# Order of gathers and grams in a DLRM tower: the last two tiles gathered in two parts in turn, wider lookups, 12 fields of the last tile on VectorE

### Which function is being tuned?

```python
e = jnp.stack([tbl_0[ids[:, 0]], ..., tbl_49[ids[:, 49]]], axis=1)      # 512 x 50 x 16
gram = jnp.einsum('bid,bjd->bij', e, e)
z = gram[:, I_IDX, J_IDX]                       # the 1225 pairs i < j
h = jnp.concatenate([z, dense_ctx], axis=1)     # 512 x 1241
h = jnp.maximum(h @ W_top1 + b_top1, 0.0)       # 512 wide
h = jnp.maximum(h @ W_top2 + b_top2, 0.0)       # 256 wide
y = h @ W_top3
```

### What does the change do?

The gathers come as early part (12 big fields) and late part (12) of a tile: both parts of tiles 0 and 1, then early 2, early 3, late 2, late 3. The grams of tiles 2 and 3 cover 38 fields. For tile 2 a further gram gives the later 12 columns (`gram_late`), and DMAs move it to `z`; for tile 3, dot products of 12 fields are computed on VectorE. Products of tile 3 stand among those of tile 2. The lookups are done in three groups of 10, 4 and 12 fields instead of six of 4 or 5, so that a compare is up to 1536 columns wide, and four PSUM banks in turn take their results instead of two; a tile's first compare stands ahead of the last sums of the tile before. `OUTS_ACT` gives ScalarE's share of the copies by step. The moves of `z` are eight instead of nine, shared by SyncE's and ScalarE's queues in every tile. Slots 5 to 10 hold the late pairs. Longer runs of removed lines are left out below, as they stand in the listing above.

```diff
-GROUP = 5
+GROUPS = [(0, 10), (10, 14), (14, 26)]
+GROUP = 12
+BANKS = [(0, 5), (5, 10), (10, 14), (14, 18), (18, 22), (22, 26)]
+GROUP_BANKS = [(0, 2), (2, 3), (3, 6)]
 PAIRS = [LO[s0] // 2 for s0, _ in GROUPS]
 PAIR_KINDS = sorted(set(PAIRS), reverse=True)
 PAIR_AT = [sum(PAIR_KINDS[:PAIR_KINDS.index(n)]) for n in PAIRS]
@@ -47,27 +51,28 @@
-LATE = 8
-EARLY = FIELDS - LATE
-EARLY_BIG = EARLY - NS
-DOTS_FROM = 2
-CHUNKS = [(0, 8), (8, 14), (14, 16)]
+EARLY = NS + 12
+LATE = FIELDS - EARLY
+EARLY_CHUNKS = [(0, 6), (6, 10), (10, 12)]
+LATE_CHUNKS = [(12, 20), (20, 24)]
+HALF = QUAD // HALVES
 SLOTS = 11
-LATE_SLOT = 7
-LATE_ROWS = FIELDS - 1
-MOVES = [(98, 13, 7, 4, 0, 10), (111, 9, 7, 3, 0, 7),
-         (0, 32, 0, 7, 0, 35), (32, 9, 0, 7, 32, 35), (41, 32, 0, 7, 0, 28), (73, 2, 0, 7, 32, 28),
-         (75, 27, 0, 7, 0, 21), (102, 20, 0, 7, 0, 14), (122, 6, 0, 7, 0, 0)]
-DENSE_AT, DENSE_SLOT = 111, 10
-SLOT_ROWS = [128] * 7 + [120] * 3 + [127]
-MOVERS = [(9, 0, 0), (5, 4, 0), (5, 4, 0), (4, 2, 3)]
-OH_RING = 8
+LATE_SLOT = 5
+LATE_AT = FIELDS - 2
+LATE_ROWS = LATE_AT + FIELDS - 1
+MOVES = [(97, 18, 5, 6, 0, 12), (0, 32, 0, 5, 0, 33), (37, 32, 0, 5, 0, 28), (69, 27, 0, 5, 0, 23),
+         (96, 22, 0, 5, 0, 18), (115, 11, 5, 6, 0, 6), (32, 5, 0, 5, 32, 33), (118, 5, 0, 5, 0, 1)]
+DENSE_AT, DENSE_ROWS, DENSE_SLOTS = 123, 4, 4
+SLOT_ROWS = [127] * 4 + [123] + [126] * 6
+SP_MOVES = [3, 4, 4, 4]
+OH_RING = 6
...
+        LATE_STEP = 2 * TILES
+        OUTS_ACT = [8, 8] + [4] * 6 + [8]
+        OUTS_DVE = [0, 0] + [4] * 6 + [0]
...
+        def look_bank(t, b):
+            n = (len(BANKS) * t + b) % 4
+            if n < 2:
+                return ps_look[n][:, :]
+            if t == LAST:
+                return ps_gram[n - 2][:, :]
+            return ps_h1[:, :, :].rearrange("p c n -> p (c n)") if n == 2 else ps_h2[:, :]
...
+        def filled_late(q, half):
+            return ps_gram[q][64 * half:64 * half + FIELDS, 0:HALF * LATE].rearrange("i (n j) -> i j n", n=HALF)
+        def samples_late(q, half):
+            at = QUAD * q + HALF * half
+            return gram[:, EARLY:FIELDS, at:at + HALF]
...
+            def late_move(t, k):
+                rows = LATE_AT + k
+                sp.dma_start(z[LATE_AT * k:LATE_AT * k + rows, t % 2, LATE_SLOT:SLOTS, :],
+                             gram[0:rows, EARLY + k:FIELDS:2, :]).then_inc(late_z_in[t], 16)
+            for t in range(2):
                 dense_to_z(t)
-                fill_z(t)
+                moves(t)
+                late_move(t, 0)
+                late_move(t, 1)
+            for t in range(2, TILES):
+                sp.wait_ge(layer1, 4 * (t - 1))
+                dense_to_z(t)
+                moves(t)
+            copied(LATE_STEP)
+            late_move(2, 0)
...
+            def early(t):
                 if t >= 2:
-                    pool.wait_ge(turned, len(CHUNKS) * (t - 1))
-                    pool.wait_ge(turned_late, t - 1)
-                for c, (k0, k1) in enumerate(CHUNKS):
+                    pool.wait_ge(turned, TURNED[t - 2])
+                for c, (k0, k1) in enumerate(EARLY_CHUNKS):
                     for k in range(k0, k1):
                         gather(t, k, rows_in[t][c])
...
+            def late(t):
+                for c, (k0, k1) in enumerate(LATE_CHUNKS):
+                    for k in range(k0, k1):
+                        gather(t, k, late_rows_in[t][c])
+            early(0)
+            late(0)
+            early(1)
+            late(1)
+            early(2)
+            early(LAST)
+            late(2)
+            for k in range(LATE):
+                gather(LAST, EARLY - NS + k, last_in[k])
...
+            def late_out():
+                act.wait_ge(gram_ok, LATE_STEP + 1)
+                for q in range(QUADS):
+                    for half in range(HALVES):
+                        act.activation(samples_late(q, half), filled_late(q, half), ACT.Copy).then_inc(gram_out_act, 1)
...
+            def last_to_z(s):
+                act.wait_ge(flipped, s + 1)
+                if s == 0:
+                    act.wait_ge(layer1, 4 * (LAST - 1))
+                act.activation(z[0:LATE_ROWS, LAST % 2, LATE_SLOT + s, :], ps_gram[s % QUADS][0:LATE_ROWS, 0:P],
+                               ACT.Copy).then_inc(late_z, 1)
...
             gram_out(0, 1)
+            moves(0)
             gram_out(1, 0)
             gram_out(1, 1)
             moves(1)
             relu1(0)
+            relu2(0)
             gram_out(2, 0)
-            relu2(0)
+            copy_y(0)
             gram_out(2, 1)
             moves(2)
-            copy_y(0)
             relu1(1)
+            gram_out(LAST, 0)
             relu2(1)
+            gram_out(LAST, 1)
+            moves(LAST)
             copy_y(1)
...
+            late_out()
+            late_move(2)
+            last_to_z(0)
+            last_to_z(1)
+            last_to_z(2)
             relu1(2)
+            last_to_z(3)
             relu2(2)
+            last_to_z(4)
             copy_y(2)
...
+            last_to_z(5)
+            relu1(LAST)
+            relu2(LAST)
+            copy_y(LAST)
...
+                dve.wait_ge(onehot_used, STEPS[len(GROUPS) * t + g + 1])
+                for b in range(*GROUP_BANKS[g]):
+                    s0, s1 = BANKS[b]
+                    rows = 2 * (s1 - s0)
+                    dve.tensor_reduce(pairs[:, s0:s1, :, :].rearrange("p f b d -> p (f b) d"),
+                                      look_bank(t, b)[:, 0:rows * PARTS].rearrange("p (r k d) -> p r d k", k=3, d=DIM),
+                                      axis=AX.X, op=ALU.add).then_inc(pairs_ok, 1)
...
+            def last_dots(k):
+                big = EARLY - NS + k
+                b = LAST % 2
+                dve.wait_ge(last_in[k], 16)
+                dve.tensor_tensor(prod[:, k % 2, 0:NS, :], emb_s[:, LAST, :, 0:DIM],
                                   emb_b[:, b, big:big + 1, 0:DIM].broadcast_to((P, NS, DIM)), ALU.mult
                                   ).then_inc(prod_ok, 1)
-                dve.tensor_tensor(prod[:, n % 2, NS:NS + big, :], emb_b[:, b, 0:big, 0:DIM],
+                dve.tensor_tensor(prod[:, k % 2, NS:NS + big, :], emb_b[:, b, 0:big, 0:DIM],
                                   emb_b[:, b, big:big + 1, 0:DIM].broadcast_to((P, big, DIM)), ALU.mult
                                   ).then_inc(prod_ok, 1)
-                dve.wait_ge(prod_ok, 2 * (n + 1))
-                if n == 0:
+                dve.wait_ge(prod_ok, 2 * (k + 1))
+                if k == 0:
                     dve.wait_ge(dots_zero, 1)
-                dve.tensor_reduce(dots[:, b, k // 2, k % 2, 0:NS + big], prod[:, n % 2, 0:NS + big, :],
+                at = LATE_AT * (k % 2)
+                dve.tensor_reduce(dots[:, k // 2, at:at + NS + big], prod[:, k % 2, 0:NS + big, :],
                                   axis=AX.X, op=ALU.add).then_inc(dots_ok, 1)
...
+            for g in range(len(BANKS)):
                 rest(g)
                 if g >= 1:
                     low_part(g - 1)
-            low_part(len(GROUPS) - 1)
+            low_part(len(BANKS) - 1)
             dve.wait_ge(iota_f_ok, 1)
-            look(0)
+            compare(0, 0)
+            look_middle(0)
+            compare(1, 0)
+            look_end(0)
             turn_small(0)
+            look_middle(1)
+            turn_early(0)
+            turn_late(0)
+            compare(2, 0)
+            look_end(1)
+            turn_small(1)
+            look_middle(2)
+            compare(3, 0)
+            look_end(2)
+            turn_small(2)
+            look_middle(3)
+            look_end(3)
+            turn_early(1)
+            turn_late(1)
             dve.wait_ge(diag_ok, 1)
             dve.tensor_scalar(eye[:, :], diag_i[:, :], 0, None, ALU.is_equal).then_inc(eye_ok, 1)
...
+            dve.memset(dots[:, :, :], 0.0).then_inc(dots_zero, 1)
             gram_out(1, 0)
             gram_out(1, 1)
             turn_small(3)
...
+            turn_early(2)
+            gram_out(2, 0)
+            gram_out(2, 1)
+            turn_early(LAST)
+            gram_out(LAST, 0)
+            gram_out(LAST, 1)
+            turn_late(2)
+            for k in range(LATE):
+                last_dots(k)
...
+            def look(t, g):
+                n = len(GROUPS) * t + g
+                b0, b1 = GROUP_BANKS[g]
+                if t == 0:
+                    pe.wait_ge(tbl3_ok, b1)
+                if len(BANKS) * t + b1 > 4:
+                    pe.wait_ge(pairs_ok, len(BANKS) * t + b1 - 4)
+                if t == LAST and g == 0:
+                    copied(1)
+                for pair in range(PAIRS[g]):
+                    c = STEPS[n] + pair
+                    pe.wait_ge(onehot_ok, c + 1)
+                    for b in range(b0, b1):
+                        s0, s1 = BANKS[b]
                         for s in range(s0, s1):
+                            at = LO_AT[s] + 2 * pair
```

(191 more changed lines are left out.)

196 lines of the change are left out of this document (42 added, 154 removed).

### Where does the old version spend its time?

The page is one execution under the profiler, slowest core; times in us unless marked ns, Lnnn a source line. Parts: engine busy times, 40 slices in busy tenths (PEclk is TensorE's granted clock), DMA queues, the critical chain, the costliest instruction groups (busy, mean ns, idle before and its releaser), DMA issues.

```text
span 153.1 us, 4501 instructions
## 1 busy us (share of the span) xinstructions
PE 104.5 (68%) x1936; PEld 95.5 (62%) x1936; DVE 115.6 (76%) x254; ACT 37.4 (24%) x87; POOL 98.8 (65%) x106
## 2 busy tenths in 40 slices
PE   0000786087508982875299998999857999489993
PEld 0000774085408871854299997899856989379992
DVE  6399999999998799999650880989971559998010
ACT  0797000000002836000050503640132044211021
POOL 2787777777777777777777787877777776400000
PEclk9999999959975899599758999599999999869999
DMA  4949999700000000432000053005100000510000
GB/s 119 332 140 350 368 459 355 263 7 6 11 7 11 7 13 6 88 81 45 9 11 6 11 112 91 11 11 122 21 9 11 6 12 9 110 20 4 0 0 1
DMA packets 7709, 12.44 MB, mean 81 GB/s; under 512 B 2655, under 2 KB 5715, under 8 KB 7562
## 3 DMA queue, kind: packets, MB, share of 16 engines
q1 hardware_dynamic: 3403, 8.68, 16.8%
q0 software_dynamic: 3168, 0.98, 5.3%
q10 hardware_dynamic: 1119, 2.50, 5.2%
HBM read 9.73 MB, written 0.03 MB: 64 GB/s over the span
## 4 chain that ended last, share of the span: by engine, by line
PE 39%; DVE 39%; issue 6%; DMA 6%; ACT 4%; SPq 3%; ACTq 1%; DVEq 0%
DVE onehot L403 19%; PE ps_h L601 16%; DVE pairs L414 8%; PE ps_gram L575 8%; PE ps_gram L601 6%; PE ps_h L617 5%; DMA tbl<-in_small_tbl 3%; DVE gram L467 2%; SPq L191 2%; DMA z<-gram 2%; DVE tbl L386 2%; DVE tbl L391 2%; DVE emb_t L446 2%; PE ps_h L647 2%; PE ps_look L554 1%
## 5 line engine op out<-in xcount | busy, mean ns | idle before, releaser
L258 POOL DMA_INDIRECT emb_b<-in_tbl,ids x96 | 96.6, 1007 | 31.2 <-issue 28.9
L554 PE MATMUL ps_look<-tbl,onehot 128*128 128x96 bf16 x472 | 32.0, 229 | 31.0 <-DVE onehot L403 30.4
L554 PEld LDWEIGHTS ps_look<-tbl,onehot 128*128 128x128 bf16 x472 | 27.2, 111 | 35.5 <-DVE tbl L391 16.4
L302 ACT ACTIVATE gram<-ps_gram 50x400 f32<-50x400 f32 (+1 forms) x40 | 19.1, 478 | 73.2 <-PE ps_gram L575 70.0
L403 DVE TENSOR_SCALAR onehot<-id_all,iota_f 128x512 bf16<-128x512 f16 (+1 forms) x108 | 33.3, 371 | 0.6 <-PE ps_look L554 0.6
L601 PE MATMUL ps_h<-z,w 128*128 128x128 f32 (+2 forms) x264 | 33.1, 287 | 0.7 <-ACT z L316 0.6
L601 PEld LDWEIGHTS ps_h<-z,w 128*128 128x128 f32 (+2 forms) x264 | 31.8, 201 | 1.3 <-issue 1.0
L467 DVE COPY gram<-ps_gram 42x336 f32<-42x336 f32 (+1 forms) x24 | 12.6, 527 | 14.4 <-PE ps_gram L575 9.3
L575 PE MATMUL ps_gram<-emb_t 16*50 16x50 f32 (+1 forms) x1024 | 16.2, 239 | 9.2 <-DVE emb_t L446 8.5
L575 PEld LDWEIGHTS ps_gram<-emb_t 16*50 16x50 f32 (+1 forms) x1024 | 14.0, 134 | 11.5 <-issue 9.9
L483 DVE TENSOR_REDUCE dots<-prod 128x42 f32<-128x672 f32 (+7 forms) x16 | 14.6, 911 | 0.5
(11 more groups left out here) (34 smaller groups left out, 40.1 us busy)
## 6 DMA issues: line engine op xcount, KB each, us to landing
id_all<-id_scratch SPq DMA_DIRECT2D x4, 832.0 KB, 11.0
w<-in_w_slots SPq DMA_DIRECT2D x1, 2816.0 KB, 13.3
emb_b<-in_tbl,ids POOLq DMA_INDIRECT x96, 2.4
tbl<-in_small_tbl ACTq DMA_DIRECT2D x2, 400.0 KB, 4.3
z<-gram SPq DMA_DIRECT2D x7, 112.0 KB
tbl<-in_small_tbl ACTq DMA_DIRECT2D x3, 256.0 KB, 5.9
w<-in_W_top SPq DMA_DIRECT2D x1, 512.0 KB, 13.8
z<-gram SPq DMA_DIRECT2D x4, 98.0 KB
```

Of the source, the lines that this page charges most:

```text
L258: pool.indirect_dma_start(out=emb_b[:, t % 2, k, 0:DIM], out_offset=None, in_=a[f"tbl_{BIG[k]}"], in_offset=bass.IndirectOffsetOnAxis(ap=i ...
L302: act.activation(samples(t, r, q, half), filled(t, q, half), ACT.Copy).then_inc(gram_out_act, 1)
L554: last = pe.matmul(ps_look[n % 2][:, 2 * PARTS * k:2 * PARTS * (k + 1)], lhsT=onehot[:, c % OH_RING, k, :], rhs=tbl3[:, at:at + 2, :, :].r ...
```

### How fast was the old version?

| | |
|---|---|
| median of three executions | 157.24 us (154.95, 157.24, 158.69) |
| profiled execution: its own time, and its span | 154.89 us, 153.1 us |
| TensorE matmul busy | 104.5 us, 1936 instructions |
| VectorE busy | 115.6 us |
| ScalarE busy | 37.4 us |
| GpSimd busy | 98.8 us |

### Faster or slower?

Faster: a run takes 4.8% less time than it did.

| | before | after |
|---|---|---|
| median | 156.43 us (four executions) | 148.66 us (148.16, 148.19, 149.12, 153.27) |
| profiled execution: its own time, and its span | 154.89 us, 153.1 us | 148.16 us, 146.3 us |
| TensorE matmul busy | 104.5 us | 108.2 us |
| VectorE busy | 115.6 us | 100.1 us |

The ratio of after to before is 0.952, with a 95% interval of 0.939 to 0.965: 7.8 us by the medians, where 3.7 were predicted. Ratios here leave out executions that fell in a slower state of the chip, medians do not, so a difference of medians is rougher than a ratio.

What follows compares the result with a forecast made beforehand. The prediction took TensorE to bound the kernel from 75 us on and VectorE's lookup work to set the pace before. Its terms, -4 - 4 + 4.3, gave -3.7 us, from 157.2 to 153.5 us, between 149.5 and 157.8.

Steps and rivals of the forecast that it cites:

- The sum -4 - 4 + 4.3: Whole kernel: earlier second tile's gram -4, filled TensorE holes -4, second gram for the third tile +4.3; -3.7 us.
- TensorE bounds the kernel before from 75 us on, the gathers don't: From 75 us to the end: TensorE busy 13.8 of 16 and 18.4 of 22 us, gathers issuing steadily until 129.
- The lookups end 4 us earlier in all: Lookups before 75 us: fewer compares and a smaller hole start the second tile's gram about 4 us earlier.
- Wide compares save 2 us: VectorE's lookups: 13 fewer instructions a tile, 35 to 40 ns each, save 0.5 us a tile, 2 in all.
- VectorE has a hole of 4.4 us, of which the new order closes 2: Lookups: VectorE waits 4.4 us for TensorE's gram and lookup; a compare and three sums in reach close about 2.
- The new work fills 4 us of TensorE's holes: TensorE, 99 to 137 us: last tile's gram and third's early slots fill holes of 5.8 us, 4 counted.
- The further gram costs 4.3 us: TensorE, third tile: a second gram over 128 samples adds 4.3 us; half a round's 64 samples took 2.28.
- 12 dots on VectorE don't bind: VectorE from 118 us: 12 dots of about 1.8 us instead of two times 8 end at 140, not binding.
- The rival, TensorE's queue stalled by transfers and flips: TensorE's in-order queue waits some 2 us at three places, clock sinks: 160 us; chance of slower by over 2%: 0.13.

### Why was the prediction wrong: the lookups were undersized, the rest of the sum came out at nothing?

The main cause of the measured outcome is the earlier end of the lookups, above all by the wide compares, which the new order of gathers lets through to the end: the second tile's gram starts 6.8 us earlier, and the last product 6.9. The prediction had this term at 4 us. TensorE's chain from the second tile's gram to the last product, read from each trace:

| kernel | gram starts, us | last product starts, us | between, us |
|---|---|---|---|
| before | 75.48 | 150.40 | 74.9 |
| changed lookups alone | 69.62 | 149.40 | 79.8 |
| the same, 12 gathers left out | 68.90 | 145.16 | 76.3 |
| new order with the old lookups | 73.69 | 148.62 | 74.9 |
| new order, 12 gathers left out | 68.10 | 143.87 | 75.8 |
| new order, narrow compares | 72.62 | 147.73 | 75.1 |
| after | 68.70 | 143.52 | 74.8 |

In the new order the stretch is 75 to 76 us, with the start anywhere from 68.1 to 73.7. In the old order it grows by 4.9 us when the start comes 5.9 us earlier: TensorE idles 2.0 us ahead of each of the last two tiles' grams, for rows that haven't landed, and 1.3 us at a place that no releaser explains. With 12 gathers left out as well the two idles of 2.0 us go, the third stays, and the growth is 1.4 us. By the ratios the lookups alone gave 1.1% (interval 0.6 to 1.7), the order alone 2.2% (below 0 to 5.0), and both together 4.8% (3.5 to 6.1). The part beyond the sum, 1.5%, isn't clear of the noise, and the traces, with 6.9 us against 1.0 and 1.8, are of one execution each. What shows that the new lookups need the new order are the two waits for gathered rows and the 3.7 us that came off when 12 gathers were left out.

The sum -4 - 4 + 4.3 becomes -6.5 with 6.8 in place of the first 4, or 150.7 us. The measured 148.66 is 2.0 lower still. Of that, 0.8 is that the kernel before has a median of 156.43 us with one more execution, and not the 157.24 that the sum started from. The rest is less than executions of one kernel differ (154.95 to 158.69 us before).

- **TensorE bounds the kernel before from 75 us on, the gathers don't.** It held: TensorE has no idle ahead of the last two tiles' grams there. With 12 gathers left out, and all later ones 15 us earlier, the kernel took 158.4 us beside 156.6 (ratio 0.969 to 1.051), which shows no gain but is too wide to settle it. What the prediction didn't see is how near the gathers were. With the lookups 5.9 us faster and the old order, TensorE idled 2.0 us ahead of each of the last two grams, and leaving out the 12 gathers took 3.7 us off.
- **The lookups end 4 us earlier in all.** This is the term that failed. They let the second tile's gram start 6.8 us earlier, 75.5 to 68.7 us, so it was 2.8 us short. Its two halves failed in opposite ways, as the next two points say.
- **Wide compares save 2 us.** This half was too small. The prediction took 0.44 ns for a column and 35 to 40 ns for an instruction from ten compares of 640 columns in 3.19 us and four of 512 in 1.05. But 1.05 us is only the part of those four that lies on the chain of waits; VectorE's timeline has 1.12 us for them, and with that the same working gives 0.31 ns and 0.12 us, or 6.4 us in all. Measured means are 385 ns at 640 columns and 553 at 1280, or 0.26 ns a column, and 13 fewer instructions a tile cut VectorE's busy time for compares from 33.3 to 25.0 us, 0.16 us for each. With the width alone undone the second tile's gram started 3.9 us later and the kernel took 152.4 us instead of 148.7. The Trainium skill, in "VectorE: DVE Perf Modes", section on the TRN2 errata, says that an instruction that reads SBUF pays a fixed extra latency, so that one large tile pays once what many small ones pay each. The trace agrees as far as a fixed part for each compare goes.
- **VectorE has a hole of 4.4 us, of which the new order closes 2.** Misread. The 4.4 us were TensorE's gram and lookup on the chain of waits, and VectorE ran ten compares beside them: it waited for TensorE only 0.6 and 0.9 us there. After the change it waited 3.2 us in the lookups, more than before, and with the narrow compares in the same order it didn't wait for it in the lookups at all. So part of the 8.3 us that the compares saved went into waiting, and the start moved by only 3.9.
- **The new work fills 4 us of TensorE's holes.** Wrong in its account. The holes behind the start of the second tile's gram are 6.7 us in both traces: those of 99 to 137 us mostly went, and one of 4.1 us came at 80.2 to 84.3 us, where the last transpose of the third tile's early fields waited 2.57 us for a gathered row:

```profile
83.92 0.30 DVE L509 STREAM_TRANSPOSE emb_t<-emb_b 128x64 f32<-128x64 f32 x1 [2.57 <-DMA emb_b<-in_tbl,ids]
```

- **The further gram costs 4.3 us.** It took 5.8 us from its first matmul to its last, 0.86 of them idle. It was paid for not by filled holes but by a product chunk of the first tile, 4.55 us long before, that moved ahead of the second tile's gram, into time in which TensorE had waited 3.45 us for VectorE. So -4 + 4.3 came out near zero, as forecast, but for another reason, and that is luck.
- **12 dots on VectorE don't bind.** They end at 137.3 us, 2.7 us before the predicted 140, and TensorE took their last pair only at 139.1 us. The gathers don't bind either: without 12 of them the changed kernel took 147.5 us.
- **The rival, TensorE's queue stalled by transfers and flips.** Its three stalls of 2 us didn't come: TensorE idled 0.86 us inside the late gram, at 118.4 us, and 0.37 us at the last flip. Its clock did sink to 0.50 from 117 to 124 us, and 15 products, most of them in that stretch, took 5.7 us, while after it 12 took 2.9; the kernel before had such a stretch too, from 133 to 136 us.

The clock is not the main cause of the gain: its mean was lower after (0.87) than before (0.91). From the start of the second tile's gram on TensorE was busy 12.9 us at the lower of its two levels (0.50 of the full clock) before (75.5 to 81.7, 95.3 to 98.8 and 132.9 to 136.3 us) and 11.5 us after (83.0 to 89.8 and 117.1 to 124.0 us), so at most some 0.7 us of the gain can be the clock's, an estimate that takes work at half the clock to last twice as long. This is a sum of windows, not a run of its own.

### What carries over to other kernels?

When an engine's instructions are made wider, take the prices of a column and of an instruction from the engine's own timeline or its means, not from a piece of the chain of waits: a piece that was 0.07 us short, over widths only 128 columns apart, gave 0.44 ns a column where 0.26 was measured, and a quarter of the fixed part. A piece of another engine on that chain isn't a wait either; ask for the waits themselves. Before counting an earlier start as a gain, list for each later stage when its input lands: in this kernel the gathers came at 1.25 us each in a fixed order and left 1 of 5.9 us in the trace, until the last two tiles asked for only their first 12 fields. A wait that closes without moving the end, as with the gathers left out of the changed kernel, tells of another limit right behind it.

### What did the runs show of the hardware?

The third tile's half gram, 128 small matmuls, took 2.04 us when TensorE had waited 4.1 us ahead of it. With 12 gathers left out it began at 81.34 us without such a wait and took 4.6 us, with gaps of 0.33 and 0.56 us in it, while DMAs moved the second tile's pairs. Windows of the changed kernel with 12 gathers less (us, busy us of PE, PEld, DVE, ACT, POOL, PEclk, DMA share, GB/s):

```profile
80.00:83.00 3.00, 1.92 (x52) 1.54 (x51) 1.24 (x4) 0.81 (x4) 2.35 (x3) 1.00 0.59 126
83.00:86.00 3.00, 2.62 (x87) 2.01 (x87) 0.00 (x0) 0.33 (x2) 2.13 (x3) 0.64 0.57 122
```

and of the changed kernel:

```profile
83.00:86.00 3.00, 1.68 (x123) 1.67 (x123) 0.30 (x1) 0.00 (x0) 2.08 (x4) 0.50 0.44 88
```

At the lower clock (0.50) the changed kernel ran 123 of them in 1.68 us, and the other ran 87 in 2.62 us at 0.64, so it isn't the clock. The gaps have no releaser ("issue") and come with a DMA share of 0.57 to 0.59; their cause stays open.

Another kind of gap stands at fixed places of TensorE's program: ahead of the last 8 matmuls of the late gram in the changed kernel (0.86 us, and 2.68 with 12 gathers left out), ahead of its last 14 with the old lookups (1.66) and with narrow compares (1.48), and ahead of the first tile's products with the lookups alone (1.34, and 1.42 with 12 gathers left out). Each of the six ends 1.4 to 1.7 us after a packet of 16 KB on the queue that the profile calls "q8 instruction" has ended. That would fit TensorE having used up its instructions and waiting for the next block. It is read from the traces, and no run tested it.

The hole of 4.1 us in the changed kernel is mostly the gathers' own pace. The last row that the third tile's gram needs is the 60th gather; it was issued at 80.88 us, and the transpose behind it could start at 83.92, some 3.0 us later, where 2.5 is the median from issue to landing.
